# Attention over 8192 keys: value products in five bursts a head instead of eight, and the turn of the maxima at the end of a burst

**Trace summary.** How to read it: one execution, slowest core, us unless ns; L and a number is a source line. 1 busy time by engine, 2 the same in 40 slices (tenths; PEclk the granted TensorE clock), 3 DMA queues, 4 the chain that set the end, 5 groups by cost and what they waited for, 6 DMA issues and landing times. The chain is left out here.

```text
span 1575.4 us, 24461 instructions
## 1 busy us (share of the span) xinstructions
PE 1496.5 (95%) x7828; PEld 909.9 (58%) x7828; DVE 864.9 (55%) x1355; ACT 722.2 (46%) x1292; POOL 810.2 (51%) x206
## 2 busy tenths in 40 slices
PE   8999999999999999999999999999999986889899
PEld 6678888888544444444444444444444432567677
DVE  4343343333777667676767666676676701445442
ACT  4222222222466665565655565665565673441210
POOL 5000000000479779779778778877877974231242
PEclk9999999999999999999999999999999998889999
DMA  8277666765432332322323323223224003120020
GB/s 272 86 232 226 192 189 201 224 188 153 159 92 67 88 83 66 97 72 65 97 72 78 85 72 84 79 74 89 72 73 93 23 1 117 48 81 28 20 87 28
DMA packets 90682, 163.68 MB, mean 104 GB/s; under 512 B 8625, under 2 KB 41649, under 8 KB 83186
## 3 DMA queue, kind: packets, MB, share of 16 engines
q1 hardware_dynamic: 90610, 162.86, 35.9%
HBM read 102.14 MB, written 53.61 MB: 99 GB/s over the span
## 5 line engine op out<-in xcount | busy, mean ns | idle before, releaser
L693 DVE TENSOR_REDUCE parts<-pass 128x1 f32<-128x512 f32 x952 | 583.9, 683 | 268.1 <-PE pass L600 267.5
L732 POOL TENSOR_TENSOR pool_sum<-prob,pool_sum 128x2048 f32<-128x2048 f32 x140 | 641.2, 4580 | 59.3 <-ACT prob L761 49.3
L761 ACT ACTIVATE prob<-score 128x512 f32<-128x512 f32 x992 | 517.1, 614 | 333.6 <-PE score L621 321.2
L621 PE MATMUL score<-q,keys 97*128 97x512 f32 x992 | 410.9, 418 | 10.8 <-ACT prob L761 9.7
L600 PE MATMUL pass<-keys,q 96*128 96x512 f32 x952 | 411.3, 432 | 7.2 <-ACT q L765 4.7
L729 POOL TENSOR_TENSOR pool_sum<-prob 128x2048 f32<-128x2048 f32 x16 | 73.3, 4579 | 515.2 <-ACT prob L761 515.2
L621 PEld LDWEIGHTS score<-q,keys 97*128 97x128 f32 x992 | 188.4, 190 | 152.9 <-issue 109.3
L600 PEld LDWEIGHTS pass<-keys,q 96*128 96x128 f32 x952 | 180.2, 189 | 135.0 <-DVE parts L693 112.6
L635 PE MATMUL out_ps<-prob,vh 128*32 128x512 f32 x2048 | 249.1, 604 | 5.4 <-ACT prob L761 4.4
L249 ACT ACTIVATE khi<-proj,bk_sb 128x512 fp32r<-128x512 f32 x64 | 43.9, 690 | 223.0 <-PE proj L385 211.0
L635 PEld LDWEIGHTS out_ps<-prob,vh 128*32 128x32 f32 x2048 | 53.9, 110 | 118.5 <-issue 111.8
(11 more groups left out here) (192 smaller groups left out, 1325.5 us busy)
## 6 DMA issues: line engine op xcount, KB each, us to landing
keys<-keys_high SPq DMA_DIRECT2D x112, 256.0 KB, 4.6
keys_high<-khi SPq DMA_DIRECT2D x16, 1024.0 KB, 4.4
keys_low<-klo SPq DMA_DIRECT2D x16, 1024.0 KB, 7.8
values<-o_part SPq DMA_DIRECT2D x16, 1024.0 KB, 9.1
vh<-values SPq DMA_DIRECT2D x16, 1024.0 KB, 4.8
o_part<-in_ctxT SPq DMA_DIRECT2D x15, 1024.0 KB, 11.1
keys<-keys_low SPq DMA_DIRECT2D x56, 256.0 KB, 4.2
w_raw<-in_experts SPq DMA_DIRECT2D x8, 1024.0 KB, 5.2
```

The source lines that it names most:

```text
L621: pe.matmul(score_bank(u, h, k)[:, :], keys[0:KM, u, k * P:(k + 1) * P], q2[0:KM, u, :], start=True, stop=True).then_inc(score_ready, 1)
L693: dve.tensor_reduce(parts[:, n % C, n // C:n // C + 1], pass1[bank_of(u, n)][:, :], AX.X, ALU.max).then_inc(part_done, 1)
L732: pool.tensor_tensor(pool_sum[:, u, :], four(q), pool_sum[:, u, :], ALU.add).then_inc(pool_added, 1)
L761: act.activation(prob[:, k % SLOTS, :], score_bank(u, h, k)[:, :], ACT.Exp, scale=1.0 / math.sqrt(HD)).then_inc(exp_done, 1)
```

**Starting point.**

- time, median of 3: 1578.98 us (1576.8 to 1578.98)
- profiled execution: 1577.08 us, span 1575.4 us
- TensorE busy: 1496.5 us (95%)
- VectorE busy: 864.9 us (55%)
- ScalarE busy: 722.2 us (46%)
- GpSimd busy: 810.2 us (51%)
- mean granted TensorE clock: 0.979
- maxima reduction on VectorE (L693): 952 of 683 ns
- addition of weights on GpSimd (L732): 140 of 4580 ns
- value products (L635): 249.1 us busy
- score products (L621): 410.9 us busy
- maxima products (L600): 411.3 us busy

**Task.**

```python
q = (layernorm(x) @ Wq + bq)      # 512 x 512, 16 heads of 32
k = (ctx @ Wk + bk)               # 8192 x 512
v = (ctx @ Wv + bv)
scores = einsum('bhqd,bhkd->bhqk', q, k) / sqrt(32)
attn = softmax(scores, axis=-1)
out = einsum('bhqk,bhkd->bhqd', attn, v)
x = x + out @ Wo + bo             # then linear attention and experts
```

**Patch.** A head's value products stand in five bursts, behind steps 17, 30, 43, 56 and behind step 4 of the next head, with 3, 4, 3, 3 and 3 quads. The turn stands at the end of the burst at step 56, and ScalarE's copy behind exponential 56. The last denominators of the head before are made in the burst at step 17. The marks B and P change places: GpSimd still adds ten times a head, and in the last head seven times where it was six.

```diff
--- before.py
+++ after.py
@@ -35,8 +35,9 @@
 QUADS = KT // 4
 SLOTS = 32
 AHEAD = 8
-OCTETS = QUADS // 2
-DEN_AT = 1
+BURSTS = {17: (0, 1, 2), 30: (3, 4, 5, 6), 43: (7, 8, 9), 56: (10, 11, 12)}
+TAIL_AT, TAIL = 4, (13, 14, 15)
+DEN_AT, TURN_AT = 17, 56
 UNITS = C * (KEYS // 512)
 PARTS = UNITS + 1
 BANKS = 3
@@ -44,8 +45,8 @@
 
 
 
-OWNER = "BBBBPBBPBBPBBPBP"
-LAST_OWNER = "BBBBPPBPPBPPBPPP"
+OWNER = "BBBBBBBPBBPPBPBP"
+LAST_OWNER = "BBBBBBPPBPPPBPPP"
 
 
 class Chain:
@@ -621,21 +622,21 @@
                 pe.matmul(score_bank(u, h, k)[:, :], keys[0:KM, u, k * P:(k + 1) * P], q2[0:KM, u, :],
                           start=True, stop=True).then_inc(score_ready, 1)
 
-            def values(i, u, h, o, first):
+            def values(i, u, h, quads, first):
 
                 own = owners(h)
-                if o == 0:
+                if quads[0] == 0:
                     pe.wait_ge(v_in[u], 16 * (i + 1))
                     if not first:
                         pe.wait_ge(o_evac, h)
                 if is_last(h):
-                    pe.wait_ge(exp_done, KT * h + 8 * (o + 1))
-                for q in (2 * o, 2 * o + 1):
+                    pe.wait_ge(exp_done, KT * h + 4 * (quads[-1] + 1))
+                for q in quads:
                     for j in range(4):
                         m = pe.matmul(out_ps[j * HD:(j + 1) * HD, :], vh[:, u, 4 * q + j, :], prob[:, (4 * q + j) % SLOTS, :],
                                       start=q == 0, stop=q == QUADS - 1)
                     m.then_inc(pv_done, 1)
-                for q in (2 * o, 2 * o + 1):
+                for q in quads:
                     if q not in pe_quads(own):
                         continue
                     if q == pe_quads(own)[0] and not first:
@@ -658,30 +659,27 @@
                     exps, parts_done = KT * h, [PARTS * (h + d) for d in (1, 2)]
                     fresh = first and u == 0
                     before = (i, 0) if u else (i - 1, 1)
-                    for q in range(QUADS):
-                        for j, (d, n) in enumerate(units_beside(q)):
-                            scores(i, u, h, exps, 4 * q + j, first)
-                            if not last or u + d < 2:
-                                unit(i + (u + d) // 2, (u + d) % 2, h + d, parts_done[d - 1], n)
-                            if n == 1 and not (last and u == 1):
-                                turn((u + d - 1) % 2, h + d - 1)
-                        o = q // 2 - 1
-                        if q % 2 or (o < 0 and fresh):
-                            continue
-                        if o < 0:
+                    for k in range(KT):
+                        d, n = units_beside(k // 4)[k % 4]
+                        scores(i, u, h, exps, k, first)
+                        if not last or u + d < 2:
+                            unit(i + (u + d) // 2, (u + d) % 2, h + d, parts_done[d - 1], n)
+                        if k == TAIL_AT and not fresh:
                             if is_last(h):
                                 pe.wait_ge(exp_done, KT * h)
-                            values(*before, h - 1, OCTETS - 1, first and u == 1)
-                        else:
-                            values(i, u, h, o, fresh)
-                        if o == DEN_AT and not fresh:
+                            values(*before, h - 1, TAIL, first and u == 1)
+                        if k in BURSTS:
+                            values(i, u, h, BURSTS[k], fresh)
+                        if k == TURN_AT and not (last and u == 1):
+                            turn(1 - u, h + 1)
+                        if k == DEN_AT and not fresh:
                             denominators(1 - u, h - 1)
 
             pair(0, True, False)
             with pe.Fori(1, H // 2 - 1) as i:
                 pair(i, False, False)
             pair(H // 2 - 1, False, True)
-            values(H // 2 - 1, 1, H - 1, OCTETS - 1, False)
+            values(H // 2 - 1, 1, H - 1, TAIL, False)
             denominators(1, H - 1)
 
         @block.vector
@@ -744,21 +742,20 @@
 
         @block.scalar
         def _(act):
-            def exponentials(u, h, q, js, first):
-                for j in js:
-                    k = 4 * q + j
-                    if j == 0:
-                        ago = SLOTS // 4
-                        back, at = (0, q - ago) if q >= ago else (1, q - ago + QUADS)
-                        if not (first and u == 0 and back):
-                            act.wait_ge(pv_done, QUADS * (h - back) + at + 1)
-                            own = owners(h - back)
-                            if at in pe_quads(own):
-                                act.wait_ge(den_fed, len(pe_quads(OWNER)) * (h - back) + pe_quads(own).index(at) + 1)
-                            else:
-                                act.wait_ge(pool_added, pool_adds(OWNER) * (h - back) + max(pool_adds(own, at), 1))
-                    act.wait_ge(score_ready, KT * h + k + 1)
-                    act.activation(prob[:, k % SLOTS, :], score_bank(u, h, k)[:, :], ACT.Exp, scale=1.0 / math.sqrt(HD)).then_inc(exp_done, 1)
+            def exponential(u, h, k, first):
+                q = k // 4
+                if k % 4 == 0:
+                    ago = SLOTS // 4
+                    back, at = (0, q - ago) if q >= ago else (1, q - ago + QUADS)
+                    if not (first and u == 0 and back):
+                        act.wait_ge(pv_done, QUADS * (h - back) + at + 1)
+                        own = owners(h - back)
+                        if at in pe_quads(own):
+                            act.wait_ge(den_fed, len(pe_quads(OWNER)) * (h - back) + pe_quads(own).index(at) + 1)
+                        else:
+                            act.wait_ge(pool_added, pool_adds(OWNER) * (h - back) + max(pool_adds(own, at), 1))
+                act.wait_ge(score_ready, KT * h + k + 1)
+                act.activation(prob[:, k % SLOTS, :], score_bank(u, h, k)[:, :], ACT.Exp, scale=1.0 / math.sqrt(HD)).then_inc(exp_done, 1)
 
             def copy_turn(u, h):
                 act.wait_ge(turned, h + 1)
@@ -777,15 +774,13 @@
             def pair(i, first, last):
                 for u in range(2):
                     h = 2 * i + u
-                    for q in range(QUADS):
-                        exponentials(u, h, q, (0, 1), first)
-                        d, n = units_beside(q)[1]
-                        if n == 1 and not (last and u == 1):
-                            copy_turn((u + d - 1) % 2, h + d - 1)
-                        exponentials(u, h, q, (2, 3), first)
-                        if q == 1 and not (first and u == 0):
+                    for k in range(KT):
+                        if k == TAIL_AT + 1 and not (first and u == 0):
                             values_out(h - 1)
-                        if q == 2 * DEN_AT + 3 and not (first and u == 0):
+                        exponential(u, h, k, first)
+                        if k == TURN_AT and not (last and u == 1):
+                            copy_turn(1 - u, h + 1)
+                        if k == DEN_AT + 3 and not (first and u == 0):
                             denominators_out((u + 1) % 2, h - 1, first)
 
             pair(0, True, False)
```

**Predicted.** TensorE, with VectorE behind it in stretches of pairs, was taken to bound attention. Won: 1 us within heads, some 3 us at turn-arounds; lost: about 1 us in the last head. Forecast 3 us less, 1576.0 us, range 1566 to 1586.

**Outcome.** The edit hardly moved the run time (+0.45%).

The kernel after takes 1586.64 us (1584.13 to 1587.52), the kernel before 1577.79 us in the same comparison. The ratio is 1.0045 with a 95% interval of 1.0025 to 1.0066. The profiled executions differ by 9.5 us of span (1584.9 against 1575.4).

A forecast was written before the change was run, and what follows sets the result against it.

The forecast's parts named there:

- the one on the loop's turn-around: Loop turn-around: TensorE's 1.71 us wait falls on VectorE's backlog; five later pairs run faster, 0.4 us a head pair, some 3 us.
- the sum: All heads: 0.06 us a head won (1 us), some 3 us at turn-arounds won, about 1 us lost in last head's tail.
- The last head: Tail of the last head: one value quad longer, about 1 us lost.
- the sum within a head: Per head: 0.96 us lost to longer stretches (50.56 against 49.60), 1.02 us won at the turn; net 0.06 us won.
- The stretch of 13 pairs: Between bursts: eight pairs cost 4.35 us, further ones VectorE's 0.60 each; with four quads 10.92 us.
- The turn behind the burst: Turn moved behind a five-quad burst: VectorE is done, ScalarE's copy hidden; products take 1.03 instead of 2.05 us, 1.02 won.
- The strongest rival: Turn keeps 2.05 us, its copy queued behind exponentials; 15 heads lose 0.96 us each: 1593 us; slower overall had chance 0.22.

**Why the prediction was wrong.**

It forecast 1576.0 us, 3 us less than before, with a range up to 1586; the kernel took 1586.64 us, and the ratio is clearly above 1.

**The main cause** is the half clock of TensorE (1.2 of 2.4 GHz) behind its waits for ScalarE. These waits stand at two places: the turn-around of the loop over pairs of heads, where ScalarE's program jumps back to the loop's start, and the last head. Behind the turn-around the new order met the half clock in five of five places of the profiled execution, with 24 value products in 3.58 to 5.04 us instead of 2.78, the old one in two of five (fourteen of fifteen over three traces of the new order with the loop in place). The waits themselves are alike: 8.1 us in five before, 7.9 in five after. With ScalarE's loop written out, so that nothing waits at a turn-around, the two orders took 1564.3 and 1569.7 us, 5.4 us apart instead of 8.9, and the thirteen heads from the first turn to the fourteenth were no longer slower (737.9 against 739.0 us). With the last head also put back to bursts of two quads the new order took 1562.6 us, and the distance was gone. The executions of the old kernel say the same: among 33, those with a mean granted clock of 0.979 to 0.982 took 1573.8 to 1579.0 us, those with 0.972 to 0.976 took 1581.0 to 1587.0. The five of the new order, at 0.973 to 0.975, took 1584.1 to 1587.5, as the old order does at such a clock.

**The step that failed** was the one on the loop's turn-around. The prediction saw a wait of 1.71 us there and held that it would do less harm, since VectorE could work off its backlog in it: an estimated 0.4 us at each, 3 us won in all (five turn-arounds at 0.4 us make 2). The wait itself stayed. But heads that hold a turn-around take 60.9 us in the mean from turn to turn, against 59.7 before (five each), so 6.4 us were lost. Bursts at half clock hold most of that: the five after the change are together 8.3 us longer than five at full clock, while the two slow ones before, with the denominators behind one of them, are 3.7 us longer than theirs. Nor does the gain show where the clock held: the one turn-around of the new order at full clock, in the kernel with the fourth burst a step earlier, made its head 58.4 us long instead of 56.5, and in the old order a head with one at full clock takes 58.5 to 58.9 us against 57.0 with ScalarE's loop written out. Nothing in the sum had a term for the clock, although the old trace already showed the burst of 16 products behind the wait at 3.02 and 3.64 us instead of 1.92, and the row from which the wait of 1.71 us was taken has its score product at 0.80 us where others have 0.50.

The Trainium skill has this gate in "TensorE: Matmul & The Clock Gate", section "Part 1: The HAM clock gate": the clock is passed at half or in full by how busy the engine has been recently, and the monitor runs free of the program. The traces agree on the two levels: 2 us stretches read 1.00 or 0.50, and those that hold a change read between. That the same wait of 1.4 to 1.8 us is followed by half clock in some turn-arounds and not in others fits a monitor that runs free. Which part of the new surroundings, the slower 13-pair stretch ahead of the wait or the later burst, makes it fall nearly every time was not separated.

The wait comes from ScalarE's loop: in the old trace ScalarE sits idle 2.20 to 2.55 us at each turn-around with nothing that the profile shows to wait for, and with its loop written out the old order alone went from 1578.4 to 1564.3 us. A transfer of 8 KB on the DMA queue for instructions stands inside each of these five idle stretches, for instance for 0.80 us from 864.48 us on; from 620 to 1200 us the old kernel has 25 transfers on that queue, and 7 with the loop written out. The loads of the next heads, which fill the DMA engines there, are not the cause by themselves: written out, the kernel has them at the same place (share 1.03 from 860 to 862 us) with TensorE busy throughout. The Trainium skill's "Runtime: NRT & Kernel Launch", section "Instruction fetch mechanics", says that a taken branch out of the fetched pages stalls the engine for a fetch; the transfers and the vanished wait agree, though no run separated the fetch from other costs of the branch.

**The last head** was put at 1 us more, for one value quad more at its end. It cost 2.7 us in the profiled pair, and 5.5 us where ScalarE's loop was written out. It has no maxima products, so ScalarE sets the pace there and TensorE waits in front of bursts. Behind such waits a burst of four quads took 5.34 and 6.42 us instead of 3.64. The 1 us itself is about right: in the profiled pair, less the 1.70 us of its slow burst, the last head is 1.0 us longer than before. The rest is the clock, which the sum left out here too. Whether it falls there differs from execution to execution and not by the order alone: four traces with the new last head give 62.5 to 67.0 us, four with the old one 59.4 to 64.1. So putting that head back took the time from 1569.7 to 1562.6 us with the loop written out, while with the loop in place it gave 1585.5 us, not told apart from 1586.6.

**What held** is the sum within a head. The stretch of 13 pairs runs at VectorE's 0.60 us, 10.90 us with four quads where 10.92 was forecast. The turn behind the burst costs 0.97 us instead of 2.05, and no product waits for its copy. Net, the prediction had 0.06 us won a head; thirteen heads without turn-arounds took 737.9 against 739.0 us, 0.09 us a head. The strongest rival, that the turn keeps its 2.05 us, did not come.

**What the sum missed and matters less:** in every second head the maxima product ahead of the fourth burst shares its bank with the one two before it and waits 0.46 us. With that burst and the turn one step earlier, two heads took 112.9 us instead of 113.6; the time, 1582.4 us, points the same way, but its interval overlaps that of the change. Of the 3.2 us up to the first turn, half stood ahead of the first score product, which the change doesn't touch and which starts anywhere from 405.4 to 409.8 us in the eight traces. The rest is the first head, from its first score product to the turn: 47.5 and 47.6 us in two traces of the old order, 49.0 to 49.3 in five of the new one, and 48.1 with the fourth burst and the turn one step earlier. Why it is longer stays open.

**What to carry to other kernels.**

Price a change of order at the places that are not steady, the turn-around of a loop and the last iteration, in terms of the clock as well: read how long the same group of products takes right behind a pause, and compare it with its usual time. A pause that cannot be removed is best covered with a burst of work that is ready: moving one burst by two steps, into the wait, took this kernel from 1586.6 to 1566.4 us. When one engine's loop stalls the others, writing out that engine's program alone is a cheap trial; here it was worth 14 us.

**What was not expected of the hardware.**

- A loop in one engine's program cost more than the whole change under study: 14 us by the times. In the old order's two traces 12.4 us of it stand in the thirteen heads that hold its five turn-arounds; 8.1 us of that were TensorE's waits, and the two bursts at half clock behind them, with the denominators, another 3.7.
- The half clock does not come in the wait but behind it. The stretch 870 to 872 us, with TensorE busy for 1.00 of 2.00 us, is granted 1.00, and 874 to 876 us, busy throughout, 0.50.
- The same kernel meets the half clock more or less often from one execution to the next, and its time goes with it: of 33 runs of the kernel before, the quickest (1573.8 us) had a granted clock of 0.982 and the longest (1587.0 us) 0.972.
